# Row attention: making its value rows in the embedding stage and carrying them through DRAM

## The chip, the cores and the metric

The kernel runs on one core of a Trainium2 chip. The metric is device time in microseconds (us), the median of three runs. One further execution was recorded by the hardware profiler; all views below are of that execution.

## The reference, cut to what matters

The program is a small two-layer language model tower on 64 sequences of 256 tokens, 64 channels wide. Only its first two parts matter here:

```python
# embedding: hashed n-gram rows, summed
for n in (2, 3, 4):
    out = out + pad(tables[n][hash(byte_ids, n)])
m = out / 4
...
# row attention: 8 heads of 32 channels; sequences attend to sequences
mn = layernorm(m) * gamma + beta
q, k, v = (mn @ Wq), (mn @ Wk), (mn @ Wv)          # reshaped to (N, L, H, C)
g = sigmoid(mn @ Wg + bg)
att = softmax(einsum('slhc,tlhc->sth', q, k) * scale, axis=1)
o = einsum('sth,tlhc->slhc', att, v) * g
return m + o.reshape(N, L, H * C) @ Wo + bo
```

The attention weights are summed over all token positions, so they are known only when every row has been embedded. The values `v` need nothing but the row itself.

## The kernel before

The program is a chain of blocks. A block ends when all five engines have left it, and the next one begins after that; a `Kit.clear` between them sets the semaphores back. All arithmetic is in float32; each matrix product appears in the trace as two passes, so four calls are eight matmuls there.

**Embedding and logits** (`embed_and_logits`). 16 steps of 8 tiles, a tile being 128 rows. In each step GpSimd (POOL) issues 24 indirect gathers of 128 rows of 64 floats into one of two buffers `gath`. VectorE (DVE) waits for them (`picked`), adds the three tables, centres and squares (`sums_of`); ScalarE (ACT) takes the root; DVE scales (`scaled`); TensorE (PE) transposes four pairs of tiles; ACT writes the transposed rows to `yt_now` and to `YT`, which stays in SBUF for the next stage. Then PE runs over four head pairs p: `project` (q and k) and `logits`, in the order project 0, project 1, logits 0, project 2, logits 1, project 3, logits 2, logits 3. ACT copies q and DVE copies k out of PSUM (`keys`). DVE goes to the next step after the fourth `keys`. The last step is cut into two halves of four tiles. SyncE (SP) loads weights at the beginning and is then idle. At the end DVE copies `ps_att` to `LOGITS` and the block closes.

**Softmax** (`row_softmax`). A short serial block that turns `LOGITS` into the block-diagonal `MIX`.

**Row attention** (`row_attention_out`). 16 groups of 4 pairs of tiles. One step of the loop computes group g and projects group g+1. PE's order in a step is written out by hand, four turns i = 0 to 3: `attend` (32 matmuls with `MIX`), one of the projections v0, g0, g1, v1 of the next group, and `out_rows` of the pair before. ACT copies v or applies the sigmoid, DVE multiplies by the gate (`og`) and adds the residual, SP stores the result to `h1`. POOL copies the group's rows from `YT` to `yt3`. `v` has two buffers, one for the current group and one for the next.

The lines of PE's order in row attention before:

```python
for i, what in enumerate(("v0", "g0", "g1", "v1")):
    if there(g, 0):
        attend(g, b, i)
    if there(g, 1):
        project(g + 1, (b + 1) % 2, i, what)
    if there(g, 0) and i > 0:
        out_rows(g, b, i - 1)
    if i == 0 and there(g, -1):
        out_rows(g - 1, (b + 1) % 2, R - 1)
```

The stages after these (causal attention, dense experts, state-space layer, sparse experts) aren't touched. The functions that the diff touches:

Of the kernel before, what the change touches and what calls it, by code (L numbers as in the profile page):

```python
# [29 lines left out]
P = 128  # L30
# [80 lines left out]
class Weights:  # L111


    def __init__(self, kit, ctx, a):
# [27 lines left out]
        self.prior = sb("prior", [P, P])  # L142
        self.loads = self.row(a) + self.causal_stage(a) + self.dense(a) + self.rest(a)

    def row(self, a):
        bg = a["attn_bg"]
        return [(self.row_vg[0:D], a["attn_wvg"][0:D, 0, :]), (self.row_vg[D:P], a["attn_wvg"][D:P, 1, :]), (self.row_o[:], a["attn_wo"]),
# [55 lines left out]
def embed_and_logits(nc, kit, a, wts, H, YT, LOGITS):  # L203
    G, HALF = 8, 4
    STEPS = TILES // G
    with ExitStack() as c:
# [19 lines left out]
        qk = sb("qk", [P, 2, 2, 4 * P])  # L226
        zer = sb("zer", [P, 256])
        ps_t = kit.ps(c, "ps_t", [P, 4, P])
        ps_qk = kit.ps(c, "ps_qk", [P, 2, 2, 4 * P])
        ps_att = kit.ps(c, "ps_att", [P, 4, SEQ])  # L230
        tok_in, w_in, rows_ready, cleared = sem("tok_in"), sem("w_in"), sem("rows_ready"), sem("cleared")
        picked = kit.indirect["picked"]
        gath_free, ssum, root, ys_ready, t_done = sem("gath_free"), sem("ssum"), sem("root"), sem("ys_ready"), sem("t_done")
        yt_ready, proj, q_out, k_out, att_done = sem("yt_ready"), sem("proj"), sem("q_out"), sem("k_out"), sem("att_done")
        zero_ready, blank, later = sem("zero_ready"), sem("blank"), sem("later")
# [3 lines left out]
        def _(sp):  # L239
# [36 lines left out]
        def _(dve):  # L276
# [6 lines left out]
            dve.sem_inc(gath_free, 2)  # L283
            dve.memset(wts.causal_o[:], 0.0).then_inc(blank, 1)
# [96 lines left out]
        def _(act):  # L381
            act.wait_ge(w_in, 48)
            act.wait_ge(cleared, 4)

            def step(n, at, part=slice(0, G)):
# [12 lines left out]
            with act.Fori(0, STEPS - 1) as i:  # L398
                step(i, i * 4)
            step(STEPS - 1, (STEPS - 1) * 4, slice(0, HALF))  # L400
            step(STEPS, (STEPS - 1) * 4 + HALF // 2, slice(HALF, G))

        @block.tensor
        def _(pe):
            pe.wait_ge(w_in, 48)
# [18 lines left out]

            def step(n, part=slice(0, G)):
# [9 lines left out]
                logits(0, n, tiles)  # L435
                project(2, 0, tiles)
# [59 lines left out]

def row_attention_out(nc, kit, wts, H, YT, MIX, h1):

# [2006 lines left out]
```

## Time and profile before

| | |
|---|---|
| median of 3 runs | 3401.21 us (3393.78 to 3402.43) |
| the profiled execution | 3391.36 us, of which the trace spans 3389.5 us |
| embedding and logits | 0 to about 544 us |
| softmax | about 545 to 552 us |
| row attention | about 552 to 757 us, its stores and the block's end to about 762 us |
| all that follows | about 762 to 3389.5 us |

In the table the stages are delimited by their first and last instructions in the timeline. PE is TensorE's matmul row, PEld its weight loads, and PEclk the clock that was granted to TensorE as a share of 2.4 GHz, so that 1.00 is 2.4 GHz and 0.50 is 1.2 GHz. A row with "xN" merges N instructions of one kind that follow each other.

### The profile page before, as it was taken

The numbers are of one execution on the slowest core, as the hardware profiler recorded it, in microseconds if no ns is written. First come the engines' busy times: TensorE is split into PE (matmuls) and PEld (weight loads), VectorE is DVE, ScalarE is ACT, GpSimd is POOL, SyncE is SP. The second block draws the span as 40 slices with busy tenths as digits, with TensorE's granted clock in tenths as the row PEclk, the third lists the DMA queues.
The fourth block names the chain that finished last, engine by engine and source line by source line (L and its number), as shares of the span: only waits on it lengthen the run. The fifth ranks groups of instructions, "written<-read, shape, count | busy, mean of one in ns | idle before, by whom it ended". The sixth has DMA issues, their size and how long they took to land. (4 is left out here: it accounts for less than half of the span.)

```text
span 3389.5 us, 62767 instructions
## 1 busy us (share of the span) xinstructions
PE 2331.3 (69%) x17868; PEld 1481.1 (44%) x17868; DVE 1936.6 (57%) x4611; ACT 1189.9 (35%) x2357; POOL 1439.9 (42%) x1574
## 2 busy tenths in 40 slices
PE   2645558997888877999999954554424331799990
PEld 1333335765666663333333321222223320689880
DVE  2222223336888876777777648888868883011114
ACT  0111113334666653433433446666621110122220
POOL 6777771003333323333333300000007777477771
PEclk9767769998999998999999976676655555555555
DMA  2111110111000003334443513122110000444445
GB/s 57 24 25 25 25 25 10 21 25 32 19 0 0 0 1 84 84 84 86 86 87 86 163 52 112 75 99 88 62 50 25 26 25 26 105 128 128 130 108 149
DMA packets 226577, 206.57 MB, mean 61 GB/s; under 512 B 127899, under 2 KB 171193, under 8 KB 221311
## 3 DMA queue, kind: packets, MB, share of 16 engines
q1 hardware_dynamic: 151423, 146.95, 16.9%
q0 software_dynamic: 30720, 29.62, 3.3%
q10 hardware_dynamic: 44288, 28.32, 2.9%
q8 instruction: 58, 0.95, 0.1%
q14 instruction: 88, 0.72, 0.1%
HBM read 159.68 MB, written 47.25 MB: 61 GB/s over the span
## 5 line engine op out<-in xcount | busy, mean ns | idle before, releaser
L264 POOL DMA_INDIRECT gath<-in_emb,rows_now x384 | 395.0, 1029 | 128.6 <-issue 128.6
L2295 POOL DMA_INDIRECT ys_dram<-y,to x320 | 314.6, 983 | 127.7 <-issue 85.7
L1252 ACT ACTIVATE gate<-ps_g 128x512 f32<-128x512 f32 (+2 forms) x352 | 210.0, 597 | 354.4 <-PE ps_u L1314 278.4
L1965 POOL DMA_INDIRECT xs_dram<-rows,slot_now x256 | 264.4, 1033 | 113.4 <-issue 112.5
L1313 PE MATMUL ps_g<-flt,dense_up 64*128 64x512 f32 x512 | 268.7, 625 | 28.3 <-DVE hid L1188 28.3
L1314 PE MATMUL ps_u<-xw,dense_up 64*128 64x512 f32 x512 | 269.4, 628 | 0.0
L1095 POOL TENSOR_TENSOR hid<-up,wide_r 126x512 f32<-126x512 f32 (+1 forms) x96 | 125.4, 1308 | 250.7 <-DVE up L1188 246.2
L1188 DVE TENSOR_TENSOR hid<-ps_u,gate 128x512 f32<-128x512 f32 x256 | 171.5, 686 | 99.7 <-ACT gate L1252 72.8
L2278 DVE COPY y<-ps_y 128x256 f32<-128x256 f32 x80 | 34.0, 425 | 330.1 <-PE ps_y L2326 325.4
L1511 POOL TENSOR_TENSOR rs<-var,half 128x16 f32<-128x16 f32 x8 | 25.0, 3129 | 360.8 <-DVE var L1666 360.8
L354 DVE COPY qk<-ps_qk 128x512 f32<-128x512 f32 (+1 forms) x68 | 44.8, 660 | 226.6 <-PE ps_qk L413 226.6
L1329 PE MATMUL ps_d<-hid,dense_down 128*64 128x512 f32 x512 | 171.9, 617 | 0.0
L430 PE MATMUL ps_t<-ident,ys 128*128 128x128 f32 x64 | 17.2, 419 | 219.8 <-DVE ys L348 219.8
L2317 PE MATMUL ps_h<-xt,w 65*128 65x128 f32 x640 | 151.3, 414 | 11.5 <-DMA w<-in_moe_w 8.4
L2326 PEld LDWEIGHTS ps_y<-w,h 128*128 128x128 f32 x640 | 149.9, 321 | 13.5
L2317 PEld LDWEIGHTS ps_h<-xt,w 65*128 65x128 f32 x640 | 138.0, 317 | 24.6 <-issue 22.4
L2147 PE MATMUL ps_x<-ident,rows 128*64 128x128 f32 x128 | 30.2, 417 | 160.5 <-DVE rows L2034 160.5
L759 POOL TENSOR_TENSOR rs<-var,half 128x4 f32<-128x4 f32 x64 | 65.1, 1018 | 177.1 <-DVE var L828 176.2
L2326 PE MATMUL ps_y<-w,h 128*128 128x64 f32 x640 | 139.0, 395 | 0.0
L2310 PE MATMUL ps_x<-ident,x 128*64 128x128 f32 x320 | 82.5, 411 | 72.5 <-DMA x<-xs_dram 72.5
L1313 PEld LDWEIGHTS ps_g<-flt,dense_up 64*128 64x128 f32 x512 | 80.8, 185 | 117.1 <-issue 114.9
L421 PEld LDWEIGHTS ps_att<-qk 64*64 64x64 f32 x2048 | 108.4, 134 | 38.2 <-issue 38.1
(379 smaller groups left out, 6364.5 us busy)
## 6 DMA issues: line engine op xcount, KB each, us to landing
wide_x<-wexp SPq DMA_DIRECT2D x64, 512.0 KB, 7.9
wide_r<-wexp SPq DMA_DIRECT2D x256, 84.0 KB
Bb<-bc_dram SPq DMA_DIRECT2D x16, 1024.0 KB, 4.6
Cb<-bc_dram SPq DMA_DIRECT2D x16, 1024.0 KB, 5.4
w<-in_moe_w ACTq DMA_DIRECT2D x160, 96.0 KB
w<-in_moe_w SPq DMA_DIRECT2D x160, 96.0 KB
xs_dram<-pad SPq DMA_DIRECT2D x8, 1320.0 KB, 16.3
x<-xs_dram SPq DMA_DIRECT2D x80, 132.0 KB
```

The source lines that it names most:

```text
L264: pool.indirect_dma_start(gath[:, b, n, t, :], None, a[f"emb{n + 2}"], bass.IndirectOffsetOnAxis(ap=rows_now[:, b, n, t:t + 1], axis=0), b ...
L421: mm = pe.matmul(ps_att[r, p, :], qk[r, p % 2, 0, 64 * s:64 * s + 64], qk[r, p % 2, 1, 64 * s:64 * s + 64], start=False, stop=False, skip_ ...
L1095: pool.tensor_tensor(hid[r, j], up[r, j], wide_r[r, b, j], ALU.mult).then_inc(s["hid_p"], 1)
L1188: dve.tensor_tensor(up[r, j] if j < MIXED else hid[r, j % SL], ps_u[r, j % 3], gate[r, j % 4], ALU.mult).then_inc(s["upped"], 1)
L1252: act.activation(gate[r, j % 4], ps_g[r, j % 3], ACT.Silu).then_inc(s["gated"], 1)
L1313: pe.matmul(g, w13[one, e, :], flt[one, b], start=True, stop=True)
L1314: mm = pe.matmul(u, w13[other, e, :], xw[other, k], start=True, stop=True)
L1329: mm = pe.matmul(ps_d[q], w, hid[r, j % SL], start=(k == 0), stop=(j >= LAST - 1), **skip)
L1965: pool.indirect_dma_start(xs, bass.IndirectOffsetOnAxis(ap=slot_now[:, q, j, t:t + 1], axis=0), rows[:, q, j, t, :], None).then_inc(s["sca ...
L2295: pool.indirect_dma_start(ys.rearrange("p t d -> (p t) d"), bass.IndirectOffsetOnAxis(ap=to[:, b, t:t + 1], axis=0), y[:, b, t, :], None, ...
L2317: mm = pe.matmul(ps_h[:, b % 2, P * t:P * t + P], w[0:D + 1, b, t, 0:HID], xt[:, b % 2, P * t:P * t + P], start=True, stop=True)
L2326: mm = pe.matmul(ps_y[:, b % 2, D * t:D * t + D], h[:, b % 2, P * t:P * t + P], w[:, b, t, HID:HID + D], start=False, stop=True, **skip)
```

## The change

The two value projections of a group (v0, v1) are taken out of row attention. In the embedding stage each step now also multiplies its transposed rows by the value weights: `value_rows` on PE behind logits 0 and behind logits 2, two pairs of tiles each; `valued` on ACT, which copies the result to a new buffer `v_now` (two halves, alternating by step); and one store of 1 MB by SP for each step to a new DRAM tensor `row_values`. Two further PSUM tiles of one bank each hold the products. The block's SP leaves only when the last store has landed. In row attention, SP loads 1 MB for each group into `v`: groups 0 and 1 at the start, and group g+2 when the last `attend` of group g is done. `attend` waits for that load (`v_in`) in place of ACT's copy. The two loads of the value and gate weights move ahead of the other weights, and PE and ACT wait for them too.

```diff
@@ embed_and_logits, SP
+            for dst, src in wts.row_values:
+                sp.dma_start(dst, src).then_inc(w_in, 16)
...
+            def store(step, b):
+                kit.hold(sp, v_out, step * 2 + 3)
+                sp.dma_start(values[bass.ds(step, 1)].rearrange("g p c -> (g p) c"), v[:, b].rearrange("p a j c -> p (a j c)")).then_inc(v_stored[b], 16)
+            with sp.Fori(0, STEPS // 2) as i:
+                for b in range(2):
+                    store(i * 2 + b, b)
             sp.wait_ge(later, 16 * len(wts.loads))
+            for b in range(2):
+                sp.wait_ge(v_stored[b], 16 * (STEPS // 2) + 16)
@@ ACT
-            act.wait_ge(w_in, 48)
+            act.wait_ge(w_in, 80)
+            def valued(k, b, half):
+                kit.hold(act, v_done, k + 1)
+                for j in range(2):
+                    done = act.activation(v[:, b, 2 * half:2 * half + 2, j, :], ps_v[j][:], ACT.Copy)
+                done.then_inc(v_out, 1)
...
+                    if p == 1 and part.start == 0:
+                        kit.hold(act, v_stored[b], use * 16 + 16)
+                    if part == slice(0, G) and p % 2 == 1:
+                        valued(n * 2 + p // 2, b, p // 2)
+                    elif part != slice(0, G) and p == 1:
+                        valued(STEPS * 2 - 2 + part.start // HALF, b, part.start // HALF)
@@ PE
+            def value_rows(k, pairs):
+                kit.hold(pe, v_out, k + 1)
+                for i, pair in enumerate(pairs):
+                    for j in range(2):
+                        mm = pe.matmul(ps_v[j][:, i, :], yt[side[j], pair], wts.row_vg[side[j], 0:256], start=True, stop=True)
+                mm.then_inc(v_done, 1)
...
                 logits(0, n, tiles)
+                value_rows(n * 2 if part == slice(0, G) else STEPS * 2 - 2 + part.start // HALF, (0, 1))
                 project(2, 0, tiles)
                 logits(1, n, tiles)
                 project(3, 1, tiles)
                 logits(2, n, tiles)
+                if part == slice(0, G):
+                    value_rows(n * 2 + 1, (2, 3))
                 logits(3, n, tiles)
@@ row_attention_out, SP
-            with sp.Fori(0, GROUPS) as g:
+            def load(n, b):
+                sp.dma_start(v[:, b].rearrange("p a j c -> p (a j c)"), values[bass.ds(n, 1)].rearrange("g p c -> (g p) c")).then_inc(v_in, 16)
...
+            load(0, 0)
+            sp.wait_ge(v_in, 16)
+            load(1, 1)
+            with sp.Fori(0, GROUPS // 2 - 1) as i:
+                for b in range(2):
+                    g = i * 2 + b
+                    kit.hold(sp, o_done, g * R + R)
+                    kit.hold(sp, v_in, g * 16 + 32)
+                    load(g + 2, b)
+                    store(g)
@@ ACT: the two copies of v are gone, the sigmoids stay
@@ PE
             def attend(g, b, i):
-                hold(pe, proj_out, g * 4 + (1 if i < 2 else 4))
+                hold(pe, v_in, g * 16 + 16)
...
-                for i, what in enumerate(("v0", "g0", "g1", "v1")):
+                for i in range(R):
                     if there(g, 0):
                         attend(g, b, i)
-                    if there(g, 1):
-                        project(g + 1, (b + 1) % 2, i, what)
+                    if there(g, 1) and i in (1, 2):
+                        project(g + 1, (b + 1) % 2, i - 1)
```

## Rows read from the trace of the kernel before

**Rows 1.** Busy time by stretch, two groups of row attention; columns: stretch, its length, engines

```profile
577.40:589.80 12.40, 12.40 (x186) 9.10 (x184) 4.03 (x8) 4.71 (x8) 0.61 (x1) 1.00 0.13 22
```

**Rows 2.** Groups of instructions, 0 to 560 us: gathers; DVE's first instruction of a step

```profile
L264 POOL DMA_INDIRECT gath<-in_emb,rows_now x384 | 395.0, 1029 | 128.6 <-issue 128.6
...
L325 DVE CAST rows_now<-hs 128x24 uint32 x14 | 2.5, 178 | 114.7 <-DMA gath<-in_emb,rows_now 114.7
```

**Rows 3.** Timeline of row attention, PE; columns: start, duration, engine, line, operation

```profile
612.65 1.08 PE L631 MATMUL ps_o<-MIX,v 128*32 128x128 f32 x32
...
618.86 1.08 PE L631 MATMUL ps_o<-MIX,v 128*32 128x128 f32 x32
...
619.88 1.13 PE L621 MATMUL ps_p<-row_vg,yt 64*128 64x256 f32 x8
...
621.97 1.08 PE L631 MATMUL ps_o<-MIX,v 128*32 128x128 f32 x32
...
625.08 1.08 PE L631 MATMUL ps_o<-MIX,v 128*32 128x128 f32 x32
```

**Rows 4.** Timeline of row attention's last group, which projects nothing, PE

```profile
746.27 1.08 PE L631 MATMUL ps_o<-MIX,v 128*32 128x128 f32 x32
...
748.32 1.08 PE L631 MATMUL ps_o<-MIX,v 128*32 128x128 f32 x32
```

**Rows 5.** Timeline of row attention's start: POOL, PE and ACT

```profile
552.44 1.16 POOL L557 COPY yt<-YT 128x512 f32<-128x512 f32 x2 [28.43 <-POOLq L73]
...
553.19 2.08 PE L621 MATMUL ps_p<-row_vg,yt 64*128 64x256 f32 x8 [2.86 <-POOL yt L557]
...
558.38 2.42 ACT L578 ACTIVATE sig<-ps_p,row_bg 128x512 f32<-128x512 f32 x4
...
560.86 1.08 PE L631 MATMUL ps_o<-MIX,v 128*32 128x128 f32 x32
```

**Rows 6.** Timeline of the embedding stage: first step's start, then its last two steps

```profile
45.10 0.18 DVE L325 CAST rows_now<-hs 128x24 uint32 x1 [33.80 <-DMA gath<-in_emb,rows_now]
...
493.38 0.69 DVE L326 TENSOR_TENSOR sq<-gath 128x512 f32<-128x512 f32 x1 [5.18 <-DMA gath<-in_emb,rows_now]
...
518.38 3.40 PE L421 MATMUL ps_att<-qk 64*64 64x64 f32 x64
...
521.71 0.44 PE L430 MATMUL ps_t<-ident,ys 128*128 128x128 f32 x2
...
530.05 0.93 PE L421 MATMUL ps_att<-qk 64*64 64x64 f32 x16 [1.05 <-DVE qk L354]
...
532.45 0.29 ACT L388 ACTIVATE st<-st,eps 128x4 f32<-128x4 f32 x1
...
533.72 0.44 PE L430 MATMUL ps_t<-ident,ys 128*128 128x128 f32 x2
...
538.24 0.70 PE L412 MATMUL ps_qk<-yt_now,wqk 128*128 128x256 f32 x2
...
543.72 0.42 DVE L378 COPY LOGITS<-ps_att 128x256 f32<-128x256 f32 x1 [1.83 <-PE ps_att L446]
```

**Rows 7.** Groups of instructions, 540 to 800 us: ACT's copies of v

```profile
L576 ACT ACTIVATE v<-ps_p 128x512 f32<-128x512 f32 x64 | 34.8, 595 | 67.1 <-PE ps_p L621 67.1
```

**Rows 8.** DMA issues: size of one, median us from issue to landing

```profile
Bb<-bc_dram SPq DMA_DIRECT2D x16, 1024.0 KB, 4.6
...
xs_dram<-pad SPq DMA_DIRECT2D x8, 1320.0 KB, 16.3
```

**Rows 9.** The instructions that read tile Cb, 1 MB each: least, median and most time to landing

```profile
DMA to landing us min/median/max: 4.3/5.4/9.4
```

**Rows 10.** Busy time by stretch while the pad pages are stored; last columns: DMA share, GB/s

```profile
1926.00:1940.00 14.00, 14.00 (x64) 4.63 (x62) 7.56 (x12) 5.41 (x10) 1.71 (x2) 1.00 0.91 335
```

**Rows 11.** The page: the scatter of the sparse experts, and GB/s in 40 slices

```profile
GB/s 57 24 25 25 25 25 10 21 25 32 19 0 0 0 1 84 84 84 86 86 87 86 163 52 112 75 99 88 62 50 25 26 25 26 105 128 128 130 108 149
...
L2295 POOL DMA_INDIRECT ys_dram<-y,to x320 | 314.6, 983 | 127.7 <-issue 85.7
```

More of the change, by code:

```diff
@@ L200, in rest, with embed_and_logits @@
                 (self.sparse_r[:], a["moe1_wr"]), (self.prior[:], a["prior"])]
-def embed_and_logits(nc, kit, a, wts, H, YT, LOGITS):
+def embed_and_logits(nc, kit, a, wts, H, YT, LOGITS, values):
     G, HALF = 8, 4
@@ L226, in embed_and_logits @@
         qk = sb("qk", [P, 2, 2, 4 * P])
+        v = sb("v_now", [P, 2, 4, 2, 256])
         zer = sb("zer", [P, 256])
@@ L230, in embed_and_logits @@
         ps_att = kit.ps(c, "ps_att", [P, 4, SEQ])
+        ps_v = [kit.ps(c, f"ps_v{j}", [P, 2, 256]) for j in range(2)]
         tok_in, w_in, rows_ready, cleared = sem("tok_in"), sem("w_in"), sem("rows_ready"), sem("cleared")
@@ L234, in embed_and_logits @@
         yt_ready, proj, q_out, k_out, att_done = sem("yt_ready"), sem("proj"), sem("q_out"), sem("k_out"), sem("att_done")
+        v_done, v_out = sem("v_done"), sem("v_out")
+        v_stored = [sem(f"v_stored{b}") for b in range(2)]
+        side = (slice(0, D), slice(D, P))
         zero_ready, blank, later = sem("zero_ready"), sem("blank"), sem("later")
@@ L396, in step @@
                     act.activation(qk[:, p % 2, 0, 0:tiles * P], ps_qk[:, p % 2, 0, 0:tiles * P], ACT.Copy).then_inc(q_out, 1)
[L398 to L401, printed above, removed]
+                    if p == 1 and part.start == 0:
[4 more added lines that the diff above has]
+                        valued(STEPS * 2 - 2 + part.start // HALF, b, part.start // HALF)
+            with act.Fori(0, STEPS // 2 - 1) as i:
+                for b in range(2):
+                    step(i * 2 + b, (i * 2 + b) * 4, b, i)
+            step(STEPS - 2, (STEPS - 2) * 4, 0, STEPS // 2 - 1)
+            step(STEPS - 1, (STEPS - 1) * 4, 1, STEPS // 2 - 1, slice(0, HALF))
+            step(STEPS, (STEPS - 1) * 4 + HALF // 2, 1, STEPS // 2 - 1, slice(HALF, G))
         @block.tensor
         def _(pe):
-            pe.wait_ge(w_in, 48)
+            pe.wait_ge(w_in, 80)
             pe.wait_ge(cleared, 4)
@@ L548, in _ @@
                                  H[64 * l2:64 * l2 + 64, bass.ds(g * 2 * R, 2 * R), :]).then_inc(stored, 16)
+            load(0, 0)
+            sp.wait_ge(v_in, 16)
+            load(1, 1)
+            with sp.Fori(0, GROUPS // 2 - 1) as i:
+                for b in range(2):
+                    g = i * 2 + b
[3 more added lines that the diff above has]
+                    store(g)
+            store(GROUPS - 2)
+            store(GROUPS - 1)
             sp.wait_ge(stored, 16 * 2 * GROUPS)
@@ L566, in step @@
                     n, x = g + 1, (b + 1) % 2
[L567 to L570 removed]
+                    for half in range(2):
+                        hold(act, proj, n * 2 + half + 1)
+                        if half == 0:
                             hold(act, og_out, n * R - R)
                         for j in range(2):
[L574 to L578 removed]
+                            done = act.activation(sig[:, x, half, j], ps_p[half][j][:].rearrange("p (i t) -> p i t", i=R), ACT.Sigmoid, bias=bg[:, half:half + 1])
                         done.then_inc(proj_out, 1)
@@ L608, in _, with project @@
             skip = dict(skip_group_check=True)
-            def project(n, x, k, what):
+            def project(n, x, half):
                 hold(pe, yt_ready, n + 1)
-                hold(pe, proj_out, n * 4 + k - 1)
-                half = int(what[1])
-                if what[0] == "g":
-                    for j in range(2):
-                        mm = pe.matmul(ps_p[k % 2][j][:].rearrange("p (i t) -> p i t", i=R), w[side[j], 256 + P * half:256 + P * half + P], yt[side[j], x], start=True, stop=True)
-                else:
-                    for i in range(2):
-                        for j in range(2):
-                            mm = pe.matmul(ps_p[k % 2][j][:, 256 * i:256 * i + 256], yt[side[j], x, 2 * half + i], w[side[j], 0:256], start=True, stop=True)
+                hold(pe, proj_out, n * 2 + half - 1)
+                for j in range(2):
+                    mm = pe.matmul(ps_p[half][j][:].rearrange("p (i t) -> p i t", i=R), w[side[j], 256 + P * half:256 + P * half + P], yt[side[j], x], start=True, stop=True)
                 mm.then_inc(proj, 1)
             def attend(g, b, i):
-                hold(pe, proj_out, g * 4 + (1 if i < 2 else 4))
+                hold(pe, v_in, g * 16 + 16)
                 hold(pe, og_out, g * R + i - 1)
```

29 lines of the change are left out of this document (13 added, 16 removed).

## Prediction, made before the changed kernel was run

> **What bounds the kernel now.** I read the row of granted clock and busy engines over forty slices first, then the busy time by stretch for the two stages that the diff touches, then the timeline of one step of each, and last the groups of instructions and the DMA issues for prices. The chain of work that ended last covers only the final instructions, so each stage's limit has to be read from its own stretch.
>
> In the embedding stage POOL never waits for another engine: its 384 gathers are 395.0 us busy, and the 128.6 us of gaps are all its own issue [rows 2]. Together that is 523.6 us, nearly the stage. DVE stands 114.7 us before the first instruction of 14 steps, for a gather [rows 2]; 33.80 us of it come before the first step [rows 6], the rest is 80.9 / 13 = 6.2 us a step. So a step of some 32 us has about 6 us of slack on the chain DVE, ACT, PE, DVE.
>
> In row attention PE is busy all of 12.40 us in a stretch of 12.40 us, at a granted clock of 1.00, while DVE and ACT have 4.03 and 4.71 us of work [rows 1]. This stage is bound by PE. A group takes 625.08 - 612.65 = 12.43 us, in four turns of attend, one projection, out_rows [rows 3].
>
> So the change takes work from an engine that sets the end and puts it where that engine has time.
>
> **What row attention loses.** A turn with a value projection runs from 618.86 to 621.97, 3.11 us [rows 3]. The last group projects nothing, and there a turn of attend and out_rows runs from 746.27 to 748.32, 2.05 us [rows 4]. The difference, 1.06 us, is the price of a value projection on PE; its eight passes show 1.13 us of busy time, but they overlap their neighbours [rows 3]. Two are removed from each of the 15 steps that project: 15 x 2 x 1.06 = 31.8 us. A step falls to 12.43 - 2.12 = 10.31 us.
>
> Would another engine now be late? The last group is the evidence: at 2.05 us a turn, PE goes from attend to out_rows and back without a gap, with DVE's gating in between [rows 4]. ACT loses its two copies, so nothing is late there, and DVE's 4.03 us fit into 10.31. POOL's copy is now released earlier. SP's order matters: load(g+2) stands behind the last attend of group g, and store(g) behind it waits for a residual that comes several us later, so neither holds the other up. Load(g+2) is needed at the first attend of group g+2, a step later: about 10.31 us plus one out_rows (about 1.03, half a turn), 11.3 us after issue. Priced by the nearest rows, 1 MB into SBUF takes 4.6 us in the median [rows 8] and at most 9.4 us in the slowest of its twin's 16 [rows 9]. Both are inside 11.3 us, so I cost the wait at nothing. Without that cover, a load of L us makes a step of about L us.
>
> **The start of row attention.** Before, POOL starts at 552.44 and the first attend at 560.86, after all four projections and a sigmoid [rows 5]. After, this attend waits only for load(0). I let SP issue it half a us after the block opens (my estimate), so at 4.6 us it lands some 5.1 us after 552.44: 3.3 us earlier. The gate projections and sigmoids, now without the copies of v, end near the first attend's end. PE's clock is low here: the first value projection takes 2.08 us [rows 5] for the 1.13 us that it takes at clock 1.00 [rows 3], after PE had stood idle, so the first attends may run at 1.2 GHz. I take back 0.8 us for that: -2.5 us, bounds -3.3 and, with a load at 9.4 us, +1.5.
>
> **What the embedding steps gain.** Each adds two value_rows on PE (2.1 us at full clock, 4.2 us at half, going by 2.08 and 1.13 us [rows 3, 5]), four copies of 595 ns on ACT [rows 7] and one store on SP. Only the first value_rows, ahead of project 2, lies on the chain that brings DVE back to its next step: 1.06 to 2.1 us against 6.2 us of slack [rows 2]. ACT's copies end while PE is in project 2, so they delay no q. I cost 14 steps at nothing; if the slack were gone, each would cost 1 to 2 us. SP is otherwise idle after its weight loads; its queue has nothing behind a store but the next one. The two earlier weight loads delay PE by about 1 us some 45 us before it is needed: nothing.
>
> Whether POOL gets slower beside the stores isn't in this stage's rows. The scatters of the last stages are the nearest: 983 ns each, with gaps of the same sort, in a stretch where 105 to 149 GB/s move [rows 11], against 1029 ns here [rows 2] at 25 GB/s. So 1 MB a step, some 33 GB/s more, should cost POOL nothing; the bounds are 0 and, should each gather grow as much as the two rows differ, 384 x 46 ns = 17.7 us.
>
> **The embedding stage's end is exposed.** From the next to last step on, PE and its partners form one chain. Step 14's first value_rows puts everything back by 1.06 us. The second goes between logits 2 and 3, the 64 passes at 518.38 [rows 6], and its two ACT copies stand ahead of the next root. PE is then free at 521.71 + 2.1 = 523.8, but the root waits for the copies: logits 2 end at about 521.1, the products at 522.2, the copies near 523.6, and from a root to the transposes pass 533.72 - 532.45 = 1.27 us [rows 6]. Transposes at 524.8, 3.1 us late. In the first half of step 15, PE stood 1.05 us waiting for DVE's keys [rows 6]; its value_rows fill that hole, 0 to 1. In the second half they are bare: 1.06. Sum 4.2 us.
>
> Then the block must wait for the last store. Its products end where project 2 begins, 538.24 + 4.2 = 542.4 [rows 6]; two copies and two hand-overs make 543.9; issue at 544.2. The copy to LOGITS, before at 543.72 for 0.42 us [rows 6], ends at 548.3. A store of 1 MB is not in the trace. Below, it is a load's 4.6 us [rows 8]; above, the 16.3 us of the pad pages, 1.3 MB each, eight issued together [rows 8] which move at 335 GB/s [rows 10]. At that rate 1 MB is 3.1 us, so most of the 16.3 is queueing behind each other; I take 4.6: landing at 548.8, 0.5 us past the copy. With 16.3 it would be 12.2 us past it.
>
> **A gather that lands beside a store.** Store 13 is on its way while the last gathers of step 14 land, and DVE starts on these at once (5.18 us of waiting before 493.38 [rows 6]). The delay is between 0 and a store's 4.6 us; 24 gathers issued over a whole step mostly precede the store, so I take 1 us. In earlier steps the slack hides it. The Trainium skill, DMA: Bandwidth & Descriptors, Queues, rings and completion order, says that a DMA engine drains a whole packet of one queue before it turns to the next; by that rule the small gathers wait behind the store's large rows, the delay goes towards the 4.6 us, and the sum becomes 3.6 us worse. No row here shows a gather beside such a store.
>
> **The sum.** -31.8 (row attention) - 2.5 (its start) + 4.2 (PE at the end of the embedding) + 0.5 (last store) + 1.0 (gathers) = -28.6 us. The profiled execution took 3391.36 us, so 3362.8 on its scale. The median of the runs is 9.85 us higher, so I forecast 3401.21 - 28.6 = 3372.6 us. Within 0.3%, some 10 us, is about what a measurement of this kernel can't tell from no change.
>
> **Rivals.**
>
> *Gathers land late*: each by nearly a store's time. What speaks for it is that both share the DMA engines; against it, that DVE has 6.2 us in hand in all steps but the last. Only step 14 pays: 3.6 us more, 3376 us. By the Trainium skill, DMA: Bandwidth & Descriptors, Queues, rings and completion order, this is the case to come.
>
> *The transfers at the stage boundary are dear*: the last store takes 16.3 us and load(0) 9.4. For it: a store of this size has no row of its own. Against: 335 GB/s [rows 10]. The store adds 11.7 us, the start 4.0: about -13 us, 3388 us, still faster by 0.4%.
>
> *POOL pays for the stores*: the gathers, which set the pace of the embedding, get 46 ns longer, and the chain's end is as above. -28.6 + 17.7 = -10.9, 3390 us; at 74 ns each the gain is gone. Against it stand the scatters [rows 11]. I put this as no change, on whose edge it lies.
>
> *The loads bind row attention*: a step then lasts as long as a load from DRAM beside the h1 stores. With no other row changed, the other terms give -2.5 + 5.7 = +3.2 us, so the gain is gone when a step takes 12.43 - 3.2 / 15 = 12.2 us, and at 12.9 us the kernel is slower by 10 us. At 16.3 us, the dearest 1 MB-sized row [rows 8], a step loses 3.9 us: 15 x 3.9 + 3.2 = +61 us, 3462 us. Against it: no 1 MB load took more than 9.4 us [rows 9].
>
> **How the numbers follow.** Forecast 0.62; late gathers 0.12; dear transfers 0.12; POOL pays 0.08; loads bind 0.06. The first three are faster by over 0.3%: 0.86. Same 0.08, slower 0.06. The range's low end: 31.8 + 3.3 off, 4.2 on, no delay, -30.9, and the runs' scatter below their median (7.4 us): 3363. Its high end is the dear-transfer case, 3388. Left out are the last two cases and the edges of the others.
>
> **What would show it.** Row attention's steps at about 10.3 us with PE busy throughout; turns of 2.05 and 3.11 us; its first attend about 5 us after POOL's copy. In the embedding, POOL's gathers at 1029 ns and still no releaser; DVE's wait per step down from 6.2 to 4 or 5 us. The copy to LOGITS about 5 us later, and the next block less than 1 us behind it. I am wrong if PE in row attention waits for a DMA, if the embedding's step grows beyond 32 us, or if the block stands for several us on the last store.

## The result, and the profile after

The changed kernel took 3357.56 us in the median of four runs (3356.54 to 3359.64), the kernel before 3398.51 us beside it: a ratio of 0.9887 with an interval of 0.9873 to 0.9901. It is faster, as forecast, but the forecast was 3372.6 us, and 3357.56 lies 5.4 us below the range. The profiled execution took 3359.64 us, of which the trace spans 3357.7 us.

The busy time by stretch, for one group of row attention (columns as in [rows 1]):

```profile
577.93:588.23 10.30, 10.30 (x171) 7.72 (x170) 4.06 (x7) 2.53 (x4) 0.61 (x1) 1.00 0.43 128
```

PE is still the bound: busy for all of 10.30 us at a granted clock of 1.00, where a group took 12.43 [rows 3]. ACT's work is down from 4.71 to 2.53 us for lack of the two copies. The timeline of PE over a step that has no wait:

```profile
573.54 1.08 PE L687 MATMUL ps_o<-MIX,v 128*32 128x128 f32 x32
...
575.58 1.08 PE L687 MATMUL ps_o<-MIX,v 128*32 128x128 f32 x32
576.60 1.13 PE L677 MATMUL ps_p<-yt,row_vg 64*128 64x512 f32 x4
577.65 1.10 PE L697 MATMUL ps_h<-row_o,og 128*128 128x64 f32 x8
578.69 1.08 PE L687 MATMUL ps_o<-MIX,v 128*32 128x128 f32 x32
...
583.84 1.08 PE L687 MATMUL ps_o<-MIX,v 128*32 128x128 f32 x32
```

A turn without a projection lasts 575.58 - 573.54 = 2.04 us, one with the gate's 3.11 us, the step 10.30 us: what [rows 3, 4] made one expect. The timeline of the stage's start answers to [rows 5]:

```profile
558.81 1.16 POOL L624 COPY yt<-YT 128x512 f32<-128x512 f32 x2 [34.67 <-POOLq L73]
559.57 3.79 PE L677 MATMUL ps_p<-yt,row_vg 64*128 64x512 f32 x8 [2.86 <-POOL yt L624]
...
563.05 2.42 ACT L640 ACTIVATE sig<-ps_p,row_bg 128x512 f32<-128x512 f32 x4
...
564.41 1.95 PE L687 MATMUL ps_o<-MIX,v 128*32 128x128 f32 x64 [1.06 <-DMA v<-row_values]
```

The first attend starts 5.60 us after POOL's copy, where it was 8.42, and waits 1.06 us for load(0). That is the only time in the stage that PE waits for a load. The DMA issues, with the size of one and the median time to landing:

```profile
row_values<-v_now SPq DMA_DIRECT2D x16, 1024.0 KB, 4.0
v<-row_values SPq DMA_DIRECT2D x16, 1024.0 KB, 4.8
```

In the embedding stage, the groups of instructions that answer to [rows 2]:

```profile
L283 POOL DMA_INDIRECT gath<-in_emb,rows_now x384 | 395.1, 1029 | 128.6 <-issue 128.6
...
L347 DVE CAST rows_now<-hs 128x24 uint32 x14 | 2.5, 178 | 109.9 <-DMA gath<-in_emb,rows_now 109.9
```

POOL's gathers take 1029 ns as before and have the same gaps. DVE's wait is 4.8 us shorter over 14 steps; the first of them is 33.94 us in place of 33.80. Last, the timeline of the stage's end, which answers to [rows 6]:

```profile
496.26 0.69 DVE L348 TENSOR_TENSOR sq<-gath 128x512 f32<-128x512 f32 x1 [7.79 <-DMA gath<-in_emb,rows_now]
...
502.05 0.30 ACT L417 ACTIVATE st<-st,eps 128x8 f32<-128x8 f32 x1 [10.23 <-DVE st L363]
...
533.53 0.93 PE L459 MATMUL ps_att<-qk 64*64 64x64 f32 x16 [0.36 <-DVE qk L376]
...
543.52 1.14 PE L468 MATMUL ps_v<-row_vg,yt_now 64*128 64x256 f32 x8
...
550.08 0.42 DVE L400 COPY LOGITS<-ps_att 128x256 f32<-128x256 f32 x1 [1.83 <-PE ps_att L495]
...
551.86 0.91 DVE L516 MEMSET MIX<- 128x1024 f32 x1 [1.35 <-PEq L73]
```

Step 14 starts 2.9 us later than in the profile before, and the copy to LOGITS 6.4 us later. The next block opens 551.86 - 550.08 = 1.78 us behind that copy, and did so 545.48 - 543.72 = 1.76 us behind it before: nobody waits for the last store. The line of before:

```profile
545.48 0.91 DVE L467 MEMSET MIX<- 128x1024 f32 x1 [1.33 <-PEq L73]
```

The table shows how the stages of all profiled kernels stand, each read from the start or end of the instructions named. "LOGITS" is the start of the copy to LOGITS, "row" goes from the first copy into `yt3` to the last store to `h1`, "causal" and "dense" from the first root of their blocks to the last one, or to the last `H`, "rest" from the causal block's first root to the last output. All in us.

| kernel | median (runs) | LOGITS | row | causal | dense | rest |
|---|---|---|---|---|---|---|
| before | 3398.51 (4) | 543.7 | 206.1 | 462.6 | 690.8 | 2619.4 |
| e1_before_again | 3392.65 (12) | 543.9 | 206.0 | 462.4 | 691.4 | 2621.6 |
| e3_make_only | 3396.62 (10) | 548.3 | 207.9 | 460.9 | 690.9 | 2620.8 |
| e5_pad_before | 3400.21 (12) | 545.0 | 207.3 | 462.9 | 692.5 | 2623.5 |
| e7_dram_only | 3393.82 (12) | 546.0 | 206.1 | 462.2 | 691.0 | 2620.4 |
| e11_act_by_two | 3396.81 (10) | 550.1 | 206.1 | 462.9 | 691.3 | 2618.8 |
| e12_pad_dve | 3399.85 (1) | 548.2 | 207.6 | 463.1 | 692.6 | 2620.5 |
| e13_pad_pe | 3393.0 (1) | 545.7 | 206.0 | 462.3 | 690.7 | 2619.0 |
| e14_pad_act | 3396.58 (1) | 544.8 | 207.6 | 462.4 | 694.1 | 2620.9 |
| e15_pad_dve40 | 3393.39 (1) | 544.9 | 206.1 | 459.5 | 691.3 | 2617.0 |
| after | 3357.56 (4) | 550.1 | 171.1 | 461.5 | 688.7 | 2616.2 |
| e2_after_again | 3355.61 (4) | 547.0 | 170.4 | 461.1 | 688.8 | 2614.2 |
| e4_load_only | 3358.0 (4) | 544.8 | 170.4 | 461.5 | 690.5 | 2622.2 |
| e6_pad_after | 3361.33 (4) | 548.4 | 170.4 | 458.6 | 690.9 | 2618.8 |
| e8_store_later | 3357.0 (4) | 550.2 | 170.3 | 460.5 | 688.5 | 2613.7 |
| e9_loads_x2 | 3370.64 (1) | 548.0 | 177.8 | 461.2 | 691.5 | 2622.1 |
| e10_loads_x4 | 3458.87 (1) | 549.1 | 267.6 | 461.4 | 692.2 | 2619.8 |
| e16_pad_dve_after | 3361.26 (1) | 549.7 | 170.3 | 458.5 | 690.9 | 2617.0 |

### The profile page after: what moved, and what is told of

Its sections match the earlier page's. It is cut to its first block and busy times, and to the rows that moved or that the text cites. A ratio compares the mean times of both kernels' runs of the same rounds, so it can differ in the third digit from the quotient of the medians.

```text
span 3357.7 us, 62925 instructions
## 1 busy us (share of the span) xinstructions
PE 2329.8 (69%) x17860; PEld 1480.9 (44%) x17868; DVE 1936.5 (58%) x4611; ACT 1179.4 (35%) x2349; POOL 1438.2 (43%) x1574
## 5 line engine op out<-in xcount | busy, mean ns | idle before, releaser
L283 POOL DMA_INDIRECT gath<-in_emb,rows_now x384 | 395.1, 1029 | 128.6 <-issue 128.6
L2021 POOL DMA_INDIRECT xs_dram<-rows,slot_now x256 | 263.5, 1029 | 113.8 <-issue 113.5
```

The source lines that it names most:

```text
L283: pool.indirect_dma_start(gath[:, b, n, t, :], None, a[f"emb{n + 2}"], bass.IndirectOffsetOnAxis(ap=rows_now[:, b, n, t:t + 1], axis=0), b ...
L2021: pool.indirect_dma_start(xs, bass.IndirectOffsetOnAxis(ap=slot_now[:, q, j, t:t + 1], axis=0), rows[:, q, j, t, :], None).then_inc(s["sca ...
```

## Experiments

**Both kernels again.** In the two profiles, the part up to the causal block's first root became 767.1 - 738.1 = 29.0 us shorter, the prediction's -28.6; but the time fell by 31.7 us between the two profiled executions and by 41 between the medians. *Theory A*: the change acts only in the first three stages, and what is missing is the scatter of the kernel before. *Theory B*: the stages behind have really got shorter. Nothing is edited.

> The kernel before, unchanged, against itself. Theory A (the change acts only in the embedding, the softmax and row attention; the rest of the measured 41 us is that the runs of the kernel before scatter and its profiled execution was at their low end): ratio 1, times spread over some 10 us, 3391 to 3402, and a second profile whose row attention ends at 757 us like the first while the later stages are some us longer. Theory B (the change saves another 10 us outside these stages): times spread no more than the 3 us of the changed kernel and all above 3393.

> The changed kernel, unchanged, timed five rounds. Theory A: ratio 0.991 to 0.9915 (29 to 30 us), its profile's row attention ending near 728 us as in the first. Theory B: ratio 0.988 (41 us).

The kernel before took 3392.65 us over 12 runs (3389.62 to 3400.84), and 3394.77 over the 23 runs of it that served as comparison; two later groups of 23 and 13 gave 3396.09 and 3395.48. So the median of three that I had built on, 3401.21 us, was some 5.7 us high against these. The changed kernel came out at 3355.61 us, a ratio of 0.9885 (0.9871 to 0.9899), so the gain is about 39 us, and the ratio is nearer to B's 0.988 than to A's 0.991. In the table "rest" is 3 to 7 us lower for the two profiles of the changed kernel than for the two of the kernel before, where two executions of one program differ by 2.2 and 2.0 us. A explains the forecast's base. B holds for these profiles, but not as a fixed property of the change: e8, e9 and e10 below, which differ from the changed kernel only in SP's program and a buffer, have 2613.7, 2622.1 and 2619.8.

**One half of the change at a time.** e3 has the changed embedding stage and the row attention of before, which ignores the stored values. e4 has the embedding of before and the changed row attention, which loads 1 MB for each group from rows of the embedding table in place of the values.

```diff
 e3: embed_and_logits as after, row_attention_out as before
 e4: embed_and_logits as before, row_attention_out as after, with
+    values = a["emb2"][0:65536].rearrange("(g p r) d -> g p (r d)", g=16, p=128)
```

> The changed embedding with the row attention of before, which projects its own values: the values are made and stored and never read. By the steps of the prediction the copy to LOGITS comes 5 to 6.4 us later than before and nothing else changes: 3398 + 6 = 3404 us. If the stores made POOL slower, the stage would grow by up to 17 us more. If making the values had a hidden gain, the time would be at or under that of before.

> The embedding of before with the changed row attention, which loads 1 MB per group from rows of an embedding table in place of the values: the output is not the reference's. Row attention alone should give 31.8 us in its steps and 2.5 to 3 at its start: 3398 - 35 = 3363 us; steps of 10.3 us. If row attention were worth the whole 41 us and more, the time would be 3351.

Making the values cost 3396.62 us, a ratio of 1.0005 (0.9996 to 1.0015): +1.9 us (the interval allows -1.4 to +5.1), not the 6 expected. Loading them gave 3358.0 us, a ratio of 0.9891 (0.9876 to 0.9905): -36.8 us. Nearly the whole gain is row attention's, and the embedding hides more of the work than I gave it credit for. The halves add up to -34.9 us, some 4 us less than the whole change gives, and neither shortens the later stages ("rest" 2620.8 and 2622.2): that part of the gain shows only with both.

**Is it the store that makes gathers late?** In e8, the changed kernel, each store of step n is held until DVE's sums of step n+1 are done (`ssum` counts one for each step from step 0 on), so it doesn't run beside the last gathers of a step, for which DVE waits.

```diff
                 kit.hold(sp, v_out, step * 2 + 3)
+                kit.hold(sp, ssum, step + 2)
                 sp.dma_start(values...)
```

> The changed kernel, but SP holds the store of step n until DVE has read the gathers of step n+1, so that no store moves while DVE waits for a gather. If the store delays the gathers: DVE's first instruction of every step stands at 32.0 us from the last, with no steps of 34 and 30 us in turn; that of step 14 near 493.4 us; and the copy to LOGITS comes near 547 us, as it does in one of the two profiles of the changed kernel and 3 us earlier than in the other. Median 3355.6 less 0 to 3 us. If the gathers were late for another reason, steps of 34 and 30 us stay.

DVE's starts on steps 11 to 13 in the changed kernel, from its timeline (step 14 stands above):

```profile
398.68 0.68 DVE L348 TENSOR_TENSOR sq<-gath 128x512 f32<-128x512 f32 x1
432.46 0.68 DVE L348 TENSOR_TENSOR sq<-gath 128x512 f32<-128x512 f32 x1
462.16 0.68 DVE L348 TENSOR_TENSOR sq<-gath 128x512 f32<-128x512 f32 x1
```

and with the stores held back, on steps 12 to 14:

```profile
430.47 0.68 DVE L349 TENSOR_TENSOR sq<-gath 128x512 f32<-128x512 f32 x1
462.52 0.68 DVE L349 TENSOR_TENSOR sq<-gath 128x512 f32<-128x512 f32 x1
494.32 0.69 DVE L349 TENSOR_TENSOR sq<-gath 128x512 f32<-128x512 f32 x1 [6.23 <-DMA gath<-in_emb,rows_now]
```

With the stores beside the gathers the distances are 33.8, 29.7 and 34.1 us (to 496.26); without, 32.1 and 31.8, as before the change. So the store makes the gathers some 2 us late, in every second step. That a late step makes the next store late as well, which then misses the next gathers, would explain the alternation; it is only argued. The Trainium skill, DMA: Bandwidth & Descriptors, Queues, rings and completion order, says that a DMA engine drains a whole packet of one queue before it turns to the next; gathers that wait so for a store's packets agree with the lateness, though it is nearer to 2 us than to the 4.0 of a whole store. The time didn't follow: 3357.0 us, a ratio of 0.9888 (0.9872 to 0.9904). Step 14 came at 494.32, but the copy to LOGITS only at 550.2. Store 13, now issued at 500.21, runs beside the gathers of step 15's first half, and DVE waits for them for 1.76 us, in place of 0.36 in e2:

```profile
510.70 0.42 DVE L349 TENSOR_TENSOR sq<-gath 128x256 f32<-128x256 f32 x1 [1.76 <-DMA gath<-in_emb,rows_now]
```

Behind that, PE's granted clock was 0.66 in 522 to 532 us and 0.83 in the ten behind, against 0.83 and 1.00 in e2. Holding the stores back moved the lateness to another place.

**How much cover a load has.** Each load into `v` comes behind one (e9) or three (e10) loads of the same size into a spare buffer, whose landing SP waits for. The cut diff is that of e10.

```diff
             def load(n, b):
+                for x in range(3):
+                    sp.dma_start(more[:, x]..., values[bass.ds(n, 1)]...).then_inc(v_more, 16)
+                sp.wait_ge(v_more, n * 48 + 48)
                 sp.dma_start(v[:, b]..., values[bass.ds(n, 1)]...).then_inc(v_in, 16)
```

> The changed kernel, where SP loads each group's values twice: once into a spare buffer, whose landing it waits for, and then into place; a group's values so come a second load later. By the prediction's condition (a load has 11.3 us from its issue to the attend that needs it) two loads in a row, 2 x 4.8 = 9.6 us going by the 4.8 us of one in the changed kernel, still fit: steps stay at 10.3 us with PE busy throughout, and only the first attend comes some 4.8 us later, so about +5 us on the changed kernel, near 3361 us. By the rival (the loads already bind, or are within a few us of it: the first attend of a step waits as soon as a load takes longer) each of the steps grows by up to 4.8 us: 14 x 4.8 = 67 us more, near 3424 us.

> The changed kernel, where SP loads each group's values four times: three times at once into spare buffers, whose landing it waits for, and then into place. Three loads of 1 MB together at the 335 GB/s of the pad pages are some 9.4 us, with the price of the first one's start some 11, and then 4.8: about 15 us for the 11.3 us that the prediction gave to a load. So here it should bind: steps of 14 to 15 us in place of 10.3, PE idle for about 4 us before the first attend of each, 14 x 4 = 56 us more, and the start later by 11: 3357 + 56 + 11, near 3424 us. If the steps stay at 10.3, loads are covered by more than was worked out; if they grow to more than 16, DMA engines serve loads and h1 stores worse together.

The timeline of PE with two loads in a row, at the first attend of the second and the third group:

```profile
588.23 1.08 PE L692 MATMUL ps_o<-MIX,v 128*32 128x128 f32 x32
...
599.00 1.08 PE L692 MATMUL ps_o<-MIX,v 128*32 128x128 f32 x32 [0.40 <-DMA v<-row_values]
```

SP issues the first of the two loads at 587.70, and the second just misses the attend that was due at 588.23 + 10.30 = 598.53. It is the only step with a wait; the very first attend waits 5.48 us. So a load has 598.53 - 587.70 = 10.8 us, near the 11.3 of the prediction, and needs 4.8. The single run took 3370.64 us where 3361 was expected: row attention is 177.8 - 171.1 = 6.7 us longer, and "rest" 5.9. With four loads:

```profile
588.28 1.94 PE L692 MATMUL ps_o<-MIX,v 128*32 128x128 f32 x32 [5.07 <-DMA v<-row_values]
592.05 1.94 PE L692 MATMUL ps_o<-MIX,v 128*32 128x128 f32 x32
...
604.75 1.08 PE L692 MATMUL ps_o<-MIX,v 128*32 128x128 f32 x32 [2.46 <-DMA v<-row_values]
607.09 1.94 PE L692 MATMUL ps_o<-MIX,v 128*32 128x128 f32 x32
...
621.69 1.94 PE L692 MATMUL ps_o<-MIX,v 128*32 128x128 f32 x32 [5.01 <-DMA v<-row_values]
```

The loads bind. From the second group's first attend (588.28) to the last's (805.84) a step is 15.54 us, where 14 to 15 were expected; the run took 3458.87 us, 35 us more than expected. The timeline of SP:

```profile
588.13 1.30 SPq L597 DMA_DIRECT2D more<-row_values  x3
599.20 0.33 SPq L599 DMA_DIRECT2D v<-row_values  x1
...
604.60 1.31 SPq L597 DMA_DIRECT2D more<-row_values  x3
```

One group's loads begin when those of the group before have landed, so a step lasts as long as its loads, as the prediction has it for a load without cover. PE stood waiting for 39.6 of these 217.6 us and was busy for 178.0, with work that takes 14 x 10.30 = 144.2 us at a granted clock of 1.00. Behind each wait shown, the first or the second attend takes 1.94 us in place of 1.08, and the granted clock is 0.81 on average. While the loads set the step, that slower work mostly fills time in which PE would have waited (argued, not shown). This is the rival "loads bind row attention" made real.

**ACT's table loads.** The changed kernel's ACT loop takes two steps at a time, and ACT_TABLE_LOAD (1.28 us ahead of the root) appears 6 times from 60 to 500 us, where it was 14 times. e11 changes the form of that loop alone, in the kernel before.

```diff
-            with act.Fori(0, STEPS - 1) as i:
-                step(i, i * 4)
+            with act.Fori(0, STEPS // 2 - 1) as i:
+                for b in range(2):
+                    step(i * 2 + b, (i * 2 + b) * 4)
+            step(STEPS - 2, (STEPS - 2) * 4)
```

> The kernel before, with nothing changed but ACT's loop over the embedding steps, which now takes two steps at a time and leaves the one before the last outside, as in the changed kernel. What it tells: whether the table loads that fall away in the changed kernel come from that form of the loop alone. If so, ACT_TABLE_LOAD before the root appears in about half of the steps, and the steps 14 and 15 lose it, so that the copy to LOGITS comes about 1.3 us earlier than in the kernel before, from a start of step 14 that is the same; the median moves by no more than that, ratio 0.999 to 1.000, plus or minus the few us by which later stages move whenever the code of an earlier block gets longer. If the table loads stay, they fell away for the copies of v on ACT and not for the loop.

The groups of instructions of ACT, from 60 to 500 us:

```profile
L388 ACT ACT_TABLE_LOAD x6 | 7.7, 1283 | 83.5 <-DVE st L341 83.5
```

So the loop's form alone removes them, and step 14's root comes 501.18 - 495.09 = 6.09 us after DVE's start, where it was 500.44 - 493.38 = 7.06. The Trainium skill, ScalarE activation tables: per-element evaluation and per-set limits, Table sets in the compiler and the runtime, says that loads are placed per block of the program, and 6 for 14 with two steps in the loop's body agree. The time stayed (3396.81 us, ratio 1.0002, 0.999 to 1.0014), and the copy to LOGITS came at 550.1, six us late rather than one early: step 14 starts 1.7 us later than in the kernel before, and from there the end takes 55.00 us in place of 50.34. The reason shows in e12 too, whose embedding is that of the kernel before, and where the end takes 53.95 us. The timeline of PE and the windows of the kernel before, which go with its 530.05 in [rows 6]:

```profile
523.44 1.05 PE L412 MATMUL ps_qk<-yt_now,wqk 128*128 128x256 f32 x2 [1.29 <-ACT YT L392]
...
531.98 1.81 PE L421 MATMUL ps_att<-qk 64*64 64x64 f32 x32
```

```profile
522.00:532.00 10.00, 7.66 (x51) 5.42 (x49) 4.20 (x12) 2.17 (x5) 1.71 (x2) 0.83 0.04 10
532.00:542.00 10.00, 8.71 (x99) 7.03 (x98) 2.73 (x7) 3.13 (x8) 0.00 (x0) 1.00 0.01 2
```

and of e12:

```profile
524.06 0.67 PE L412 MATMUL ps_qk<-yt_now,wqk 128*128 128x256 f32 x2 [1.29 <-ACT YT L392]
...
530.83 0.93 PE L421 MATMUL ps_att<-qk 64*64 64x64 f32 x16 [2.84 <-DVE qk L354]
...
533.05 2.57 PE L421 MATMUL ps_att<-qk 64*64 64x64 f32 x32
```

```profile
522.00:532.00 10.00, 5.87 (x54) 4.53 (x53) 4.29 (x12) 2.17 (x5) 2.38 (x3) 1.00 0.06 10
532.00:542.00 10.00, 8.71 (x56) 6.37 (x56) 1.88 (x5) 2.35 (x6) 0.00 (x0) 0.52 0.01 2
```

PE's wait for DVE's keys is 2.84 us here for 1.05 before, but the keys are not late: the logits behind them start 530.83 - 494.25 = 36.58 us after step 14's start, and 530.05 - 493.38 = 36.67 before. PE is early. Its four projections ahead of them took 0.59 to 0.67 us each, and 1.05 to 1.06 at a lower clock before. What costs time is that PE's clock is low later: 0.52 in 532 to 542 us, where it was 1.00, so that the 32 passes take 2.57 us for 1.81. Where the low stretch falls ahead of the keys, the wait for them hides it; behind them nothing does. Of the nine profiles with the embedding of before, five (LOGITS at 543.7 to 545.0) wait about 1 us at that place and end 50.3 to 50.6 us after step 14's start; four (544.8 to 548.2) wait 2.7 to 2.8 and end 51.5 to 54.0 us after it; e11 waits 2.71, with a clock of 0.50 in the same stretch. In the seven profiles with the changed embedding and stores not held back, the wait is at most 0.36 us: value_rows fill it.

**Where the later stages get their difference.** *Theory C*: pauses between an engine's instructions fall on others when code ahead gets longer. *Theory D*: the values leave something behind, such as another place of the DRAM tensors. e5 and e6 put 20 idle semaphore increments on DVE and 20 on PE into the softmax block, e7 only declares the DRAM tensor.

```diff
 e5 (before), e6 (after):
+            for _ in range(20):
+                dve.sem_inc(kit.held, 1)
             dve.memset(MIX[:], 0.0)
...
+            for _ in range(20):
+                pe.sem_inc(kit.held, 1)
             pe.wait_ge(twice_ready, 1)
 e7 (before):
+    values = nc.dram_tensor("row_values", (TILES // 8, P, 8 * 256), F32).ap()
```

> The kernel before with 20 semaphore increments more on DVE and 20 on PE at the start of the softmax block, which no one waits for: the work is the same, but all later code of these two engines stands elsewhere in their instruction streams. Theory C (later stages differ between the kernels because pauses in instruction issue fall on other instructions): the stretch from causal attention's first rs on POOL to the last output store, 2619.4 and 2621.6 us in two profiles of before against 2616.2 and 2614.2 in two of the changed kernel, moves by 2 us or more, and the dense stage leaves its 691 us. Theory D (something that the values leave behind, such as the place of DRAM tensors, makes the later stages shorter): both stay, and the median is 3395 plus 1 us for the increments.

> The changed kernel with the same 40 increments. Theory C: the dense stage leaves 688.7 us and the later stages their 2614 to 2616 us, by 2 us or more either way, and the median moves from 3355.6 by a few us. Theory D: dense stage 688.7, later stages 2614 to 2616, median 3355.6 plus 1.

> The kernel before with the 16.8 MB DRAM tensor declared ahead of the others and never used. Theory D, if the places of the DRAM tensors do it: dense stage 688.7 us, later stages 2615, median some 5 us under before. Theory C: nothing changes, ratio 1.000 within 0.1%.

The DRAM tensor alone does nothing that can be told from the scatter: 3393.82 us, ratio 0.9991 (0.9982 to 1.0001), dense stage 691.0. The padding cost 1.8 us in the softmax but moved the dense stage by +1.7 us in the kernel before and +2.2 in the changed one, and "rest" by +4.1 and +2.6, against the first profile of each; ratios 1.0013 (1.0005 to 1.0022) and 0.9896 (0.988 to 0.9912). So D, as far as the place of the tensor goes, falls, and instructions that do no work move later stages, as C has it. Four more runs ask whose instructions are meant: the same padding on DVE alone (e12), PE alone (e13), ACT alone (e14), 40 on DVE (e15), and 20 on DVE in the changed kernel (e16).

> The kernel before, with twenty semaphore increments on DVE alone in the softmax block, that nobody waits for; PE's instructions are as they were. The padding of DVE and PE moved the dense stage from 690.8 to 692.5 us in its profile. If what shifts is where DVE's own instructions lie, the dense stage, from its first root to its last H, is again more than 0.5 us off 690.8 here; if it was PE's, it comes back to 690.8 within 0.2 us. No stage before the softmax should move by more than it does between runs of the kernel before.

> The kernel before with twenty semaphore increments on PE alone in the softmax block, that nobody waits for. With the same on DVE alone the dense stage took 692.6 us from its first root to its last H, with both 692.5, without any 690.8. If only the place of DVE's instructions matters there: 690.8, within 0.5. If any engine's does: off by more than 0.5 us.

> The kernel before with twenty semaphore increments on ACT alone in the softmax block. If only the place of DVE's instructions matters: dense stage 690.8 us, within 0.5. If any engine's does: off by more than 0.5 us.

> The kernel before with forty semaphore increments on DVE in place of twenty. If what counts is the mere length of what precedes, the dense stage grows on, beyond 692.6 us; if it is the place at which DVE's instructions come to lie, it may come back to 690.8 or lie on the other side of it. Nothing else is expected to move, but for the increments' own time in the softmax (twenty cost 1.7 us there, so forty 3.4).

> The changed kernel with twenty semaphore increments on DVE alone in the softmax block. The dense stage took 688.7 us in the changed kernel, and 690.9 with the padding on DVE and PE. If DVE's place is what shifts it: 690.9, within 0.3; if PE's: 688.7.

PE's padding leaves every stage where it was (dense 690.7, row 206.0). DVE's moves dense to 692.6 in the kernel before and from 688.7 to 690.9 in the changed one, just what the padding of both engines did (692.5, 690.9). ACT's moves it by 3.3 us, to 694.1. Forty on DVE bring it back to 691.3 and shorten causal to 459.5. So it isn't length. The traces show two things in the dense stage.

The first is its opening, up to DVE's first write of `H`. It takes 62.1 to 62.8 us in seven profiles with a dense stage of 690.5 to 691.4 us (before, e1, e4, e7, e11, e13, e15), and 65.3 to 65.9 us in e5, e12 and e14. The windows from 40 to 48 us after the stage's start show PE's granted clock there, in the kernel before, e12 and e14:

```profile
1308.10:1316.10 8.00, 6.56 (x30) 2.39 (x32) 5.30 (x11) 2.84 (x5) 0.03 (x1) 1.00 0.06 11
1315.90:1323.90 8.00, 6.30 (x18) 1.70 (x18) 4.01 (x10) 1.78 (x3) 0.00 (x0) 0.60 0.03 10
1311.50:1319.50 8.00, 6.30 (x18) 1.68 (x16) 4.16 (x11) 1.78 (x3) 0.00 (x0) 0.61 0.02 6
```

The changed kernel takes 61.6 us, but e9 and e10, which differ from it in SP's program, one buffer and one semaphore, take 64.4 and 65.3 us, with 0.79 and 0.57 in that window. So the clock's fall is not bound to where DVE's or ACT's instructions lie, and these are single executions; when it comes stays open. The 1.3 to 1.9 us that row attention takes longer in e3, e5, e12 and e14 go with a low clock too: 0.71 to 0.78 in 5 to 10 us after the first copy into `yt3`, and 0.94 to 0.98 in before, e1, e13 and e15.

The second is the 31 writes of `H` behind the first. Over them the changed kernel gains 1.6 us on the kernel before, in jumps of 0.3 to 0.4 us, and e2, e8, e9 and e10, where DVE's code is as long, gain 1.6 to 1.8 at the same places. With DVE's padding the changed kernel is 0.6 to 0.8 us behind the kernel before (e6, e16), and the padded kernel before is 1.4 to 1.5 ahead of it (e5, e12); with PE's padding it stays within 0.2, with ACT's it is 0.5 ahead. So the jumps go with the place of DVE's code. DVE has pauses of 0.39 to 0.65 us in this stage in which it waits for nothing that the profile shows ("issue"), and they stand before other instructions when its code is longer. From DVE's timeline, one in the kernel before, then one in e12 and the first one's instruction there (all lines are two further on in e12):

```profile
1328.79 0.17 DVE L1174 TENSOR_TENSOR gt<-tp,m 128x8 f32<-128x8 f32 x1 [0.39 <-issue]
```

```profile
1297.80 0.29 DVE L1181 TENSOR_TENSOR hot<-hot,gt 128x32 f32<-128x32 f32 x2 [0.41 <-issue]
...
1339.88 0.17 DVE L1176 TENSOR_TENSOR gt<-tp,m 128x8 f32<-128x8 f32 x1
```

This is what C says; that each jump comes from such a pause is argued, not shown.

## Why the prediction was right in kind and wrong in size

*Row attention's steps*: right. Two projections at 1.06 us less make 10.31 us; measured 10.30, PE busy throughout, in every kernel with one load a group. A load takes 4.8 us of a cover that e9 puts at 10.8.

*The start*: -2.5 forecast, -2.8 measured (5.60 against 8.42 us), in part by luck: SP issued load(0) at 558.77, at once and not half a us late, it took 5.5 us and not 4.6, and the first two attends ran at a granted clock of 1.00 (1.95 us for both), so that the 0.8 us taken back for a low one did not come. Row attention in all went from about 206.1 to 170.4 us, -35.7 for a forecast of -34.3.

*The embedding's steps and POOL*: right. Gathers take 1029 ns as before, so that rival is out. A step beyond 32 us was named as a sign of being wrong; in the profile of the changed kernel steps of 33.4 to 34.4 us alternate with steps of 29.7 to 30.8 from the second on, but in the mean a step is 32.2 us, and 32.0 before. DVE's wait in steps 1 to 13 fell from 80.9 to 76.0 us, 0.4 us a step and not 1 to 2: that fits value_rows' 1.06 us less the table load of 1.28 in every second step, which I hadn't seen would go: 1.06 - 0.64 = 0.42.

*The exposed end*: mis-sized. From step 14's start on DVE to the copy to LOGITS it took 51.2 us in the mean of nine profiles with the embedding of before, and 53.25 in the seven with the changed one: +2.05 us where I had 4.2. The transposes of step 15's first half come 29.7 us after that start in place of 28.3, +1.4 where I had 3.1; a table load of 1.28 us is gone there, but how much of it counts is not shown, as e11's transposes (27.94 us) are hardly earlier than those of before (27.90 to 28.65). From these transposes to the next it is +0.1, the hole filled as forecast. From there to the copy it is +0.5 where I had 1.06: 10.0 us in the profile I read and four more of the nine, but 11.6 to 12.7 in the other four, whose clock was low there, and 11.0 to 11.2 in six of the seven. The kernel before had nearly its shortest end, 50.34 us, in the profile I read.

*Late gathers*: right. Step 14 starts at 494.0 us in the mean of the nine and at 495.4 in the seven, +1.4 for +1.0; e8 shows that the stores do it. *The last store*: 0 for +0.5. So the embedding's end costs 548.7 - 545.2 = 3.4 us in the mean of the two sets, for 5.7 forecast.

*Where it failed.* Two steps. First, "The median of the runs is 9.85 us higher, so I forecast 3401.21 - 28.6": the kernel before is at about 3395.5 us over the later runs, so the base was 5.7 us too high. Second, the sum ended with row attention; the prediction gave all later stages nothing, because they aren't touched, and their rest fell from 2619.4 and 2621.6 in two profiles to 2616.2 and 2614.2, in the mean 5.3 us (not in every profile: e9 has 2622.1). Of that, 2.3 are the dense stage's, most of them the jumps above, and 1.2 the causal stage's; where the others come from stays open. The two sizes above add 2.3 (the end) and 1.4 (row attention). Together 5.7 + 5.3 + 2.3 + 1.4 = 14.7 of the 15.0 us between 3372.6 and 3357.6; the four come from different sets of runs and profiles, so that they meet so closely is partly luck. The range was closed below by -30.9 and the runs' scatter, and held no term for the later stages.

*The rivals*: gathers do come late, for 1.4 us and not for the 4.6 that would have made 3376; the transfers at the boundary cost nothing more than forecast; POOL doesn't pay; the loads bind only when they are made four times as long.

## What to carry to other kernels

Work that one stage does on the engine which bounds it can be made in a stage where that engine has holes, and carried through DRAM, as long as its transfer takes less than the time between its issue and its use (4.8 of 10.8 us here; two in a row still fitted but for one wait of 0.40 us); the price is at the source stage's exposed end, and partly disappears in holes that are already there. Build a forecast on many runs of the kernel before, or compare profiled executions stage by stage, not on a median of three. A stage that isn't touched is not a stage that stays: give it an uncertainty of its own, here some 5 us either way ("rest" lies between 2613.7 and 2623.5 in the table), and read small gains only against several profiles.

## What the runs showed of the hardware that was not expected

- Code that does no work, ahead of a stage, changes the stage: behind its opening, the dense stage gained 1.4 to 1.5 us from 20 idle instructions on DVE in the kernel before and lost over 2 us by them in the changed one, both in jumps of 0.3 to 0.4 us; kernels with the same length of code on DVE agree in these jumps within about 0.2 us.
- A stretch of low granted clock costs by where it falls. In the dense stage's opening, 0.57 to 0.61 in place of 1.00 over 8 us goes with 2.5 to 3.8 us. At the embedding's end the four projections at 1.05 us for 0.59 cost nothing ahead of a wait for keys; 0.52 over the 10 us behind it goes with an end 3.6 us later (53.95 against 50.34 us).
- A store of 1 MB takes 4.0 us and makes gathers beside it about 2 us late; a load of 1 MB takes 4.8 us by itself, and three issued together 6.9 us in the median and 10.5 at most.
